# Dots of two samples in one 54x54 matmul, a tile's four parts back to back

## What was changed

One matmul now takes the 54 vectors of two neighbouring samples and gives 54x54 dots, of which the two 27x27 blocks on the diagonal are used; two such matmuls stand in the two halves of the PSUM partitions. The products of 54 columns fill twice the room, so a tile has four parts, which take turns on the two banks, ScalarE copying the even and VectorE the odd ones. The four parts follow each other, and the look-up that stood between the halves comes behind them. prods holds one tile instead of a unit, and each tile is stored by itself (runs of 128 bytes where there were 256). ScalarE's dots copy of part 0 still stands behind its split of the previous unit's pairs; VectorE splits them behind its copy of part 1. The split of the first layer's weights moves from unit 0's first tile to its second, the turns in the prologue come one or two look-ups later, and ScalarE splits the one-hot tables one table earlier. Lines left out are renamed counters and the orders of dense_t and h2 that follow.

```diff
-QUADRANT = 32
-SAMPLES_PER_GROUP = P // QUADRANT
+PAIRED = 2
+SIDES = 2
+SIDE = P // SIDES
+BOTH = PAIRED * VECTORS
+SAMPLES_PER_GROUP = SIDES * PAIRED
 GROUPS = P // SAMPLES_PER_GROUP
-UNIT_GROUPS = TILES_PER_UNIT * GROUPS
-HALVES = 2
-HALF_GROUPS = GROUPS // HALVES
+DOTS_PARTS = 4
+PART_GROUPS = GROUPS // DOTS_PARTS
+DOTS_BANKS = 2
+PARTS_PER_BANK = DOTS_PARTS // DOTS_BANKS
...
+def tile_dots(u, j, behind=None):
+    for part in range(DOTS_PARTS):
+        yield "dots", u, j, part
+    if behind is not None:
+        yield behind
...
-    turns = {0: (0, 0), 2: (0, 1), 3: (0, 2), 4: (0, 3), 5: (0, 4), 7: (1, 0)}
+    turns = {1: (0, 0), 3: (0, 1), 4: (0, 2), 6: (0, 3), 7: (0, 4), 8: (1, 0)}
...
 def first_unit_steps(j):
     if j == 0:
-        yield "dots", 0, j, 0
-        yield "look up", 1, 0
-        yield "dots", 0, j, 1
+        yield from tile_dots(0, j, ("look up", 1, 0))
+        yield "look up", 1, 1
     else:
-        for k, g in ((1, 1), (2, None), (3, 2), (4, None), (5, 3), (6, 4)):
-            if g is not None:
-                yield "turn", 0, j, g
-            yield "look up", 1, k
-        yield "dots", 0, j, 0
-        yield "look up", 1, 7
-        yield "dots", 0, j, 1
-        for k in range(8, ONE_HOT_TABLES):
+        for g, k in ((1, 2), (2, 3), (3, None), (4, 4)):
+            yield "turn", 0, j, g
+            if k is not None:
+                yield "look up", 1, k
+        yield from tile_dots(0, j, ("look up", 1, 5))
+        for k in range(6, ONE_HOT_TABLES):
             yield "look up", 1, k
...
         yield from last_unit_steps(j)
     elif j == 0:
-        for g in range(BANKFULS - 1):
-            yield "look up", u + 1, g
-            yield "turn", u, j, g
-        yield "turn", u, j, BANKFULS - 1
-        yield "look up", u + 1, BANKFULS - 1
-        yield "dots", u, j, 0
-        yield "look up", u + 1, BANKFULS
-        yield "dots", u, j, 1
+        for k, turns in enumerate(((0,), (1,), (2,), (3, 4), ())):
+            yield "look up", u + 1, k
+            for g in turns:
+                yield "turn", u, j, g
+        yield from tile_dots(u, j, ("look up", u + 1, 5))
     else:
-        yield "look up", u + 1, BANKFULS + 1
+        yield "look up", u + 1, 6
         yield "turn", u, j, 0
         for g in range(1, 3):
             yield "hidden", u - 1, 2 * g - 2
             yield "hidden", u - 1, 2 * g - 1
             yield "turn", u, j, g
-        for k in range(BANKFULS + 2, ONE_HOT_TABLES - 1):
+        for k in range(7, ONE_HOT_TABLES - 1):
             yield "look up", u + 1, k
         for g in range(3, BANKFULS):
             yield "turn", u, j, g
             yield "hidden", u - 1, H1_CHUNKS + g - 3
-        yield "dots", u, j, 0
-        yield "look up", u + 1, ONE_HOT_TABLES - 1
-        yield "dots", u, j, 1
+        yield from tile_dots(u, j, ("look up", u + 1, ONE_HOT_TABLES - 1))
...
-        if kind == "dots" and x[2] == 1:
-            tile = (x[0], x[1])
-        elif kind == "look up" and tile is not None:
-            found[tile], tile = tuple(x), None
+        if kind == "dots" and x[2] % DOTS_BANKS == DOTS_BANKS - 1:
+            dots = tuple(x)
+        elif kind == "look up" and dots is not None:
+            found[dots], dots = tuple(x), None
...
-        prods = sb("prods", [P, VECTORS, UNIT_GROUPS])
-        dense_t = sb("dense_t", [P, 2, SAMPLES_PER_GROUP, TILES_PER_UNIT, GROUPS])
+        prods = sb("prods", [P, BOTH, GROUPS])
+        dense_t = sb("dense_t", [P, 2, TILES_PER_UNIT, P])
...
-        dots = [pb(f"dots{b}", [P, HALF_GROUPS, QUADRANT]) for b in range(HALVES)]
+        dots = [pb(f"dots{b}", [P, PART_GROUPS, SIDE]) for b in range(DOTS_BANKS)]
...
-        def store_last(engine, j, s, stored):
+        def store_products(engine, j, s, stored):
+            first = s // PAIRED * SIDE + s % PAIRED * VECTORS
+            mine = s % PAIRED * VECTORS
             engine.dma_start(
-                products_store_tile[:, :, j, s, :], prods[quadrant(s), :, j * GROUPS : (j + 1) * GROUPS]
+                products_store[:, :, j, s, :], prods[first : first + VECTORS, mine : mine + VECTORS, :]
             ).then_inc(stored, 16)
...
-            def move_unit(u):
-                for b in range(HALVES):
-                    sp.wait_ge(dots_read[b], (u + 1) * TILES_PER_UNIT)
+            def store_tile(u, j):
+                tile_out(sp, u * TILES_PER_UNIT + j)
                 if u >= 1:
                     sp.wait_ge(pairs_landed, u * LOADS)
-                if u + 2 < UNITS:
-                    load_ids((u + 2) * ID_GROUPS + 1)
                 for s in range(SAMPLES_PER_GROUP):
-                    sp.dma_start(products_store[:, :, s, :], prods[quadrant(s), :, :]).then_inc(prods_stored, 16)
-                sp.wait_ge(prods_stored, (u + 1) * STORES)
+                    store_products(sp, j, s, prods_stored)
+            def load_unit(u):
+                sp.wait_ge(prods_stored, (u + 1) * TILES_PER_UNIT * STORES)
...
                 load_ids((u + 1) * ID_GROUPS + 2)
+                store_tile(u, 0)
                 load_dense(u + 1)
                 if u + 2 < UNITS:
                     load_ids((u + 2) * ID_GROUPS)
-                move_unit(u)
-            for b in range(HALVES):
-                sp.wait_ge(dots_done[b], LAST * TILES_PER_UNIT)
+                    load_ids((u + 2) * ID_GROUPS + 1)
+                store_tile(u, 1)
+                load_unit(u)
...
-        def half_out(u, j, half):
-            src = dots[half][:, :, :VECTORS].rearrange("p g m -> p m g")
-            g0 = j * GROUPS + half * HALF_GROUPS
-            return prods[:, :, g0 : g0 + HALF_GROUPS], src
+        def part_out(part):
+            src = dots[part % DOTS_BANKS][:, :, :BOTH].rearrange("p g m -> p m g")
+            return prods[:, :, part * PART_GROUPS : (part + 1) * PART_GROUPS], src
+        def parts_done(u, j, part):
+            return (u * TILES_PER_UNIT + j) * PARTS_PER_BANK + part // DOTS_BANKS + 1
...
+            def dots_out(u, j, part):
+                act.wait_ge(prods_stored, (u * TILES_PER_UNIT + j) * STORES)
+                act.wait_ge(dots_done[0], parts_done(u, j, part))
+                nc.scalar.copy(*part_out(part)).then_inc(dots_read[0], 1)
...
-                            if x[2] == 0:
-                                if 1 <= u < LAST and j == 0:
-                                    split_pairs(u - 1)
-                                dots_out(u, j)
-                                if u == 0 and j == 0:
-                                    split_w1()
-                            elif (u, j) == (LAST, 1):
-                                last_tile_out(act)
+                            if x[2] == 0 and 1 <= u < LAST and j == 0:
+                                split_pairs(u - 1)
+                            if x[2] % DOTS_BANKS == 0:
+                                dots_out(*x)
+                            elif x == [0, 1, DOTS_PARTS - 1]:
+                                split_w1()
+                            elif x == [LAST, 1, DOTS_PARTS - 1]:
+                                tile_out(act, TILES - 1)
                                 act.wait_ge(pairs_landed, LAST * LOADS)
-                                store_last(act, 1, ACT_PART, last_stored[1])
+                                store_products(act, 1, ACT_PART, last_stored)
...
-                        if kind == "look up" and tuple(x) not in AFTER_DOTS.values():
+                        if kind == "look up" and tuple(x) not in NEXT_LOOKUP.values():
                             one_hots(*x)
-                        elif kind == "dots" and x[2] == 1:
-                            if u == 0 and j == 0:
+                        elif kind == "dots":
+                            if x == [LAST, 0, 0]:
+                                split_pairs(u - 1)
+                            if x[2] % DOTS_BANKS == 1:
+                                if tuple(x) in NEXT_LOOKUP:
+                                    one_hots(*NEXT_LOOKUP[tuple(x)])
+                                dots_out(*x)
+                            if x[2] == 1 and 1 <= u < LAST and j == 0:
+                                split_pairs(u - 1)
+                            if x == [0, 1, DOTS_PARTS - 1]:
                                 split_w1()
-                            if (u, j) in AFTER_DOTS:
-                                one_hots(*AFTER_DOTS[u, j])
-                            if u >= 1 and j == 0:
-                                split_pairs(u - 1)
-                            dots_out(u, j)
...
-            def dot_products(u, j, half):
-                q, t = u % 2, u * TILES_PER_UNIT + j
-                if half == 0:
+            def dot_products(u, j, part):
+                q, t, bank = u % 2, u * TILES_PER_UNIT + j, part % DOTS_BANKS
+                if part == 0:
                     turns = (t + 1) * BANKFULS
                     for b in range(2):
```

(119 more changed lines are left out.)

## The program it belongs to

```python
e = jnp.stack([tbl_0[ids[:, 0]], tbl_1[ids[:, 1]], ..., tbl_25[ids[:, 25]]], axis=1)
combined = jnp.concatenate([r_dense_features[:, None, :], e], axis=1)
interactions = jnp.einsum('bnd,bmd->bnm', combined, combined)
z = jnp.concatenate([r_dense_features, interactions[:, _TRIU_I, _TRIU_J]], axis=1)
h = jnp.concatenate([z, r_dense_features], axis=1)
h = jnp.maximum(h @ W_top1 + b_top1, 0.0)
h = jnp.maximum(h @ W_top2 + b_top2, 0.0)
y = h @ W_top3
```

## Where the time went without the edit

| what | before |
|---|---|
| median of 3 runs | 396.06 us (394.08 to 396.1) |
| the profiled execution, its time | 395.26 us |
| its span | 393.5 us |
| TensorE busy (matmuls) | 339.9 us, 86% |
| VectorE busy | 223.4 us, 57% |
| ScalarE busy | 171.7 us, 44% |
| GpSimd busy | 265.7 us, 68% |
| mean granted TensorE clock | 0.965 |
| TensorE busy, 90 to 130 us | 37.06 of 40 us |
| TensorE busy, 290 to 330 us | 39.52 of 40 us |
| TensorE busy, 330 to 350 us | 7.23 of 20 us |
| GpSimd waits for TensorE before its gathers | 5.2 us, 17 times |

### Its profile

One profiled execution on the slowest core, in us unless ns is written; L12 is line 12 of the kernel. 1 busy time (PEld: TensorE's weight loads), 2 busy tenths in 40 slices (PEclk: granted clock), 3 DMA queues, 4 the chain that ended last, 5 costly groups with the idle time before them and its releaser, 6 DMA issues.

```text
span 393.5 us, 14380 instructions
## 1 busy us (share of the span) xinstructions
PE 339.9 (86%) x6232; PEld 316.2 (80%) x6232; DVE 223.4 (57%) x664; ACT 171.7 (44%) x339; POOL 265.7 (68%) x282
## 2 busy tenths in 40 slices
PE   0686899998899989897999989998999999239597
PEld 0675679897889889796989989998989898238596
DVE  3798979998437864293738783596439560000000
ACT  2554444254442645263443545263527353323522
POOL 6777777777777777777777777777777777730010
PEclk9988999999999999999899999999999999859989
DMA  7998533364324533264324642363326422541230
GB/s 203 258 242 239 166 89 112 94 171 131 104 55 117 146 108 97 53 170 134 108 51 128 174 104 63 100 157 109 97 59 172 132 64 54 131 143 19 42 53 7
DMA packets 47324, 45.80 MB, mean 116 GB/s; under 512 B 31881, under 2 KB 37728, under 8 KB 47262
## 3 DMA queue, kind: packets, MB, share of 16 engines
q1 hardware_dynamic: 37612, 26.80, 25.3%
q0 software_dynamic: 8800, 17.95, 17.6%
q10 hardware_dynamic: 850, 0.15, 0.2%
HBM read 38.88 MB, written 5.98 MB: 114 GB/s over the span
## 4 chain that ended last, share of the span: by engine, by line
PE 70%; DMA 9%; issue 6%; DVE 5%; POOL 4%; SPq 3%; ACT 2%; DVEq 0%; ACTq 0%
PE acc L793 16%; PE acc L794 14%; PE dots L827 12%; PE acc L853 8%; PE acc L869 7%; PE turned L807 6%; POOL rows L454 4%; DVE one_hot L718 4%; PE acc L845 3%; DMA ids_spread<-one_hot_ids_in 3%; DMA products_scratch<-prods 3%; DMA rows<-table_in,ids_all 2%; SPq L513 2%; PE acc L903 2%; PE acc L881 2%
## 5 line engine op out<-in xcount | busy, mean ns | idle before, releaser
L454 POOL DMA_INDIRECT rows<-table_in,ids_all x272 | 263.2, 968 | 84.1 <-issue 77.4
L718 DVE TENSOR_SCALAR one_hot<-ids_spread,row_number 125x256 fp32r<-125x256 int32 x624 | 194.4, 386 | 80.2 <-PE acc L794 55.9
L793 PE MATMUL acc<-one_hot,table_hi 125*128 125x256 f32 x624 | 163.3, 300 | 17.6 <-DVE one_hot L718 16.6
L794 PE MATMUL acc<-one_hot,table_lo 125*128 125x256 f32 x624 | 154.9, 285 | 0.0
L793 PEld LDWEIGHTS acc<-one_hot,table_hi 125*128 125x128 f32 x624 | 121.2, 194 | 22.4 <-issue 11.4
L794 PEld LDWEIGHTS acc<-one_hot,table_lo 125*128 125x128 f32 x624 | 121.8, 195 | 0.3 <-issue 0.3
L607 ACT COPY E<-acc 128x128 f32<-128x128 f32 x144 | 46.3, 433 | 99.5 <-PE acc L794 99.5
L621 ACT COPY E<-turned 128x512 f32<-128x512 f32 (+1 forms) x80 | 82.7, 1058 | 4.2 <-PE turned L807 4.2
L827 PE MATMUL dots<-E 128*27 128x27 f32 x4096 | 55.0, 193 | 16.1 <-issue 10.5
L827 PEld LDWEIGHTS dots<-E 128*27 128x27 f32 x4096 | 45.1, 104 | 28.0 <-issue 21.0
L807 PE MATMUL turned<-identity,rows 128*128 128x128 f32 x288 | 44.4, 276 | 4.7 <-DMA rows<-table_in,ids_all 3.3
(11 more groups left out here) (40 smaller groups left out, 152.2 us busy)
## 6 DMA issues: line engine op xcount, KB each, us to landing
ids_spread<-one_hot_ids_in SPq DMA_DIRECT2D x24, 384.0 KB, 4.0
products_scratch<-prods SPq DMA_DIRECT2D x28, 182.2 KB
rows<-table_in,ids_all POOLq DMA_INDIRECT x272
E<-table_in SPq DMA_DIRECT2D x5, 448.0 KB
pairs_t<-products_scratch SPq DMA_DIRECT2D x14, 117.0 KB
late_stages<-table_in SPq DMA_DIRECT2D x2, 560.0 KB
rows<-dense_in SPq DMA_DIRECT2D x8, 128.0 KB, 2.4
pairs_t<-products_scratch SPq DMA_DIRECT2D x7, 104.0 KB
```

Source lines behind the costliest of these rows:

```text
L454: pool.indirect_dma_start(out=rows[:, j, n, :], out_offset=None, in_=tables[f], in_offset=bass.IndirectOffsetOnAxis(ap=ids_all[:, col : co ...
L718: nc.vector.tensor_scalar(one_hot[:r, i % ONE_HOT_RING, :], ids_spread[:r, n % ID_BUFFERS, k % PER_ID_GROUP, :], row_number[:r, kind, c : ...
L793: nc.tensor.matmul(bank[:, :UNIT], table_hi[:r, c0 + c, :], hot, start=(c == 0), stop=False)
L794: nc.tensor.matmul(bank[:, :UNIT], table_lo[:r, c0 + c, :], hot, start=False, stop=(c == chunks_of[k] - 1)).then_inc(one_hot_used, 1)
```

## Forecast, written ahead of the run

The prediction took TensorE to set the pace from 50 to 330 us. It summed 396 - 4 (dots) - 10 (issue gaps) - 3 (end) + 12 (added waits) = 391 us, between 379 and 404.

## Measured

Change in run time: +1.1%.

The changed kernel takes 397.01 us (median of 20 runs, 395.07 to 399.75) and the kernel before 393.14 us (20 runs, 390.15 to 397.55): a ratio of 1.011, 95% interval 1.0083 to 1.0136. It is slower by about 4 us. The profiled execution of the changed kernel took 397.23 us, span 395.4 us; that of before lay 2 us above its median (395.26 us), so the two spans differ by less than the medians do.

A forecast was written before the change was run, and what follows sets the result against it.

The forecast's parts named there:

- That TensorE sets the pace and GpSimd's gathers don't: From 50 to 330 us: TensorE busy over nine tenths, gathers hardly wait for it or delay it; dots' cost counts almost fully.
- Dots: Dots' matmuls on TensorE: 2048 of 54 columns, two halves overlapping, about 25 ns each, 51 us, 4 us less.
- Issue gaps: TensorE's idle time before matmuls (10.5 us) and weight loads (21.0 us): half the instructions should end most, 10 us less.
- The end: Unit 6 stores only its second tile late and the last tile's dots lose a 2.2 us issue gap: 3 us less.
- All gains: Over the whole kernel: 4 us from the dots, 10 us from issue gaps, 3 us at the end.
- What is added: First tiles: part 2 waits for ScalarE's part 0 copy behind the pairs' split; about 2 us in 6 units, 12 us.
- The rival: Dots' 54-column matmuls don't overlap: 45 ns each, 92 us instead of 55, kernel about 425 us; slower overall had 0.27.
- the forecast's other side: Whole kernel slower than before, chance 0.27; strongest way named: 54-column matmuls don't overlap, about 425 us.

## Review

### Why the prediction was wrong

**The outcome and its cause.** The forecast was 391 us, faster than before; measured were 397.01 us against 393.14 us, 1.1% slower. The main cause is the order of VectorE's work. The change makes the one-hots of the look-up behind a tile's dots only after VectorE's copy of part 1, so VectorE stands idle until TensorE gets to the dots (in units 1 to 6 some 13.1 us at each second tile, 2.4 us at each first), and the look-ups behind the dots find the ring of one-hots nearly empty and run at VectorE's pace. With that one order mended, and nothing else, the kernel took 377.08 us instead of 397.01 us. A like order put into the kernel before, with the one-hots behind the tile's last copy, raised it from 394.45 to 416.47 us.

**That TensorE sets the pace and GpSimd's gathers don't: right.** In the kernel with the mended order TensorE's period is 39.7 us a unit, and only at the end did it wait for gathered rows, 5.0 us once.

**Dots: 51 us of matmuls instead of 55, 25 ns each.** The mechanism was right (two halves of the array overlap; 45 ns a matmul would have meant 92 us), the size off by 13%: 57.7 us, 28.2 ns each. So the pairing saved no busy time; it cost 2.7 us.

**Issue gaps: 10 us less. Right in size.** Idle time before the dots' matmuls fell from 16.1 to 3.3 us, by 12.8 us. The reason given, half the instructions, is not borne out: with 4096 instructions of 54 stationary columns it was 2.9 us. Why the gaps are gone stays open.

**The end: 3 us less. Right in size, for the smaller part by the reason given.** From the start of unit 6's second dots to the end of the kernel pass 65.8 us before, 63.8 us in the changed kernel and 62.7 us with the mended order. With the mended order but the look-up back among the dots it is 65.0 us. So of the 3.1 us some 2 us come from the look-up: it no longer holds up the dots, and TensorE works on it while the products are stored and loaded, a gain that the forecast didn't count. The stores gave little: only half of the products is left to store, and its data landed 3.69 us after the last issue instead of 5.71 us, but from the end of unit 6's dots to the first matmul on its pairs passed 16.38 us instead of 17.25 us, as VectorE made 1.58 us of one-hots before its last copy (15.67 us with the mended order). The last tile's issue gap of 2.2 us went, and its dots took 3.6 instead of 4.7 us.

**All gains: 17 us together. Right in total, in part by luck.** With the order mended the kernel takes 17.4 us less than before on the same chip (377.08 against 394.45 us). With it TensorE's time for the dots, busy and idle before them, is 61.5 us instead of 71.1 us, 9.6 us where the forecast had 14 us, and the end gave 3.1 us. Some 5 us stand in no term of the forecast. A part of them lies in unit 3 of the kernel before, where the granted clock of TensorE averaged 0.72 of full speed from 186 to 192 us, between its levels of 1.2 and 2.4 GHz; in the 6 us ahead TensorE had been busy for 4.32 us, with an issue gap of 1.30 us. With the mended order the clock was 1.00 from unit 1's dots to unit 6's. How often such a dip occurs in other executions is not known.

**What is added: 12 us, the step that failed.** The forecast said that part 2 would wait for ScalarE, held up by the pairs, 2 us in each of 6 units, at first tiles alone. That wait isn't there: TensorE stood idle for 3.3 us before all the dots, and waited for a copy of ScalarE's once, 1.0 us, in unit 0. ScalarE's own wait for the pairs fell from 25.2 us in 7 places to 7.3 us in one, behind unit 6. In unit 5, for one, the loads of the pairs are issued 5.9 us ahead of the first dots (258.63 against 264.58 us), where it was 2.6 us before (261.30 against 263.93 us). Whether the smaller stores or the parts that follow each other do that was not tried apart. The forecast saw that one-hots stood behind other work on VectorE, but priced them as a part of that wait, read off the first tile only. Mending their order alone gave 19.9 us (about 21 us, if the two kernels' ratios to the kernel before are compared): about 2.2 us at each first tile, 13 us in units 1 to 6, and about 1.2 us at each second, 6 us. So the 2 us a first tile were nearly met, by luck, since another wait cost them; nothing was priced at the second tile, where no pairs are split and yet VectorE idles longest. 17.4 us of gains less 19.9 us give 2.5 us more than before, and the two kernels measured together differ by 3.9 us.

**The rival, 425 us because 54-column matmuls don't overlap,** was not what happened: they take 28.2 ns, not 45 ns. The kernel got slower on a path that the forecast's other side did not name.

The Trainium skill, in "TensorE: Matmul & The Clock Gate", section "LDWEIGHTS (loading the stationary operand)", says that the time of a weight load goes by its columns. The changed kernel with each matmul's moving columns cut to 27 fits that, but doesn't show it: 26.1 ns behind 54 stationary columns against 13.4 ns behind 27 in the kernel before, where four parts of the array took turns and not two. The page's formula, columns / 1.2 ns, would give 45 and 22.5 ns by itself, an estimate; the spacings measured here, with loads for two or four parts of the array in flight, are about 0.6 of that, and the measurement decides.

The same page, in the section "Architectural detail: the array is 16× 32×32, not 1× 128×128", says that VectorE's queue is strictly first in, first out. The trace agrees: 13.1 us idle before a copy, with one-hots behind it for which the ring had room.

### What to carry to other kernels

Where one engine feeds another through a ring, look at what it does just before it waits for that other engine: all that it can make by then should stand ahead of the wait, or the ring runs empty while the consumer is busy with something else. If a change moves a step in the consumer's list, check where each producer's work for the next step lands in its own queue. And a consumer that is busy for 98% of the time may still be starved, as here (2680 matmuls in 220 us, and 2850 with the order mended): compare how many instructions it gets through in a stretch at the same clock, not its busy share.

### What the hardware showed

- A matmul of the dots came every 13.4 ns with 27 stationary columns and four parts of the array, and every 26.1 to 28.2 ns with 54 stationary columns and two parts, whether 27 or 54 columns moved. Per part that is 52 to 56 ns in each case; stationary columns and number of parts were not varied apart.
- Idle time in which TensorE waited for nothing that the profile shows, 10.5 us before matmuls and 21.0 us before weight loads, came with 4096 instructions every 13.4 ns. With 4096 every 26.1 ns there were at most 2.9 us before matmuls and 4.1 us before weight loads.
- Four stores in runs of 128 bytes landed 3.69 us after the last issue, and four with the same number of runs of 256 bytes after 5.71 us (unit 6 in both kernels). All packets of that DMA queue rose from 37612 to 58276, and the pairs were ready no later. What a shorter run costs by itself was not tried.
